# A DLRM tower: the first table's ids spread over the partitions by a TensorE matmul instead of by a DMA

## The chip, the cores and the metric

The kernel runs on one core of one Trainium2 chip. The metric is the device time of one execution in microseconds (us). Three runs of the kernel before gave 111.27, 111.71 and 111.81 us; their median is 111.71 us.

## The reference

The reference is the forward pass of a recommendation model's tower. There are 512 samples, 128 dense features each, and 26 embedding tables of 128 columns, of which nine have 1000 rows.

```python
e = jnp.stack([tbl_0[ids[:, 0]], ..., tbl_25[ids[:, 25]]], axis=1)        # 512 x 26 x 128
combined = jnp.concatenate([dense[:, None, :], e], axis=1)               # 512 x 27 x 128
inter = jnp.einsum('bfd,bgd->bfg', combined, combined)[:, iu, ju]         # the 351 pairs f < g
z = jnp.concatenate([dense, inter], axis=1)
h = jnp.concatenate([z, dense], axis=1)                                   # 512 x 607
h = jnp.maximum(h @ W_top1 + b_top1, 0.0)                                 # 512 x 512
h = jnp.maximum(h @ W_top2 + b_top2, 0.0)                                 # 512 x 256
y = h @ W_top3                                                            # 512 x 1
```

## The kernel before, in words

The samples form four tiles of 128. The program is written out by hand for each engine: every engine has its own list of instructions and executes it in order, and semaphores join the lists.

**The nine resident tables.** The nine tables of 1000 rows are read whole into SBUF and looked up by matmul. A table lies as 125 partitions with 8 rows (chunks) each. The 512 ids of a table are needed on all partitions. SyncE (one ACT-issued transfer for table 0) loads them with a DMA that writes the same 2 KB row to 128 partitions, `ids_wide`; ScalarE converts them to fp16, `ids16` (`convert_ids`, L531). VectorE compares them with each partition's eight row numbers, which gives eight one-hot matrices of 125x512 (`one_hot`, L641). The fp32 table is split into three bf16 parts: its upper half words, and the upper parts of what remains twice (`rest`, L653, and `low`, L658, in `subtract_upper`). TensorE sums 3 parts x 8 chunks = 24 matmuls of 512 columns for each table (`look_up`, L293); the last three tables go as two halves of 256 columns (L306). VectorE's order is: one-hots of table 0, split of table 0, one-hots of table 1, and so on. For table 0 the split comes in two halves.

**The other seventeen tables.** GpSimd fetches their rows with 68 indirect DMAs (4 tiles x 17 tables, L249), in groups of 4, 4, 4, 4 and 1 per tile, as soon as `ids_sb`, all ids by sample, has landed. TensorE transposes each group (`transposes`, L268) between other work, and ScalarE or VectorE copies it into `cols` (`copy_group`, L491): groups in PSUM bank 0 go to ScalarE, those in bank 1 to VectorE. A group is written (tile, number): (3, 4) is the last one and holds the last gather alone.

**Tail.** Per tile, TensorE computes the pair products (`gram_part`, L323), which need every group of the tile in `cols` (`wait_for_tile`); VectorE rearranges them; then come layers 1 to 3 (L354, L384, L393). Before the last tile's gram TensorE's list reads: layer 1 of tile 2, transposes (3, 3), transposes (3, 4), half of layer 2 of tile 2, `wait_for_tile(3)`, gram of tile 3.

**The start of the program.** TensorE waits for the identity matrix from GpSimd and then runs matmuls whose result nobody reads: 33 narrow ones (32x28, L403) and 7 wide ones (128x128, L399). Each of them is recorded as two MATMULs, as fp32 matmuls are in this trace. Only then does its list reach the first lookup, which waits for table 0 and for the one-hots. ScalarE first waits for GpSimd's `row_index` and then issues the DMA of table 0's ids (L545). SyncE's list issues `ids_sb` (L214), table 0 (two transfers, L226), the ids of table 1 (L219), table 1, and the dense features (L228); the ids of table j from 2 on are issued once `ids16_ready` has reached j - 1.

Of the kernel before, what the change touches and what calls it, by code (L numbers as in the profile page):

```python
# [34 lines left out]
F16 = mybir.dt.float16  # L35
I32 = mybir.dt.int32
# [4 lines left out]
P = 128  # L41
Q = 32
QUADS = P // Q
SLOTS = 32
# [5 lines left out]
WARM = 7  # L50
WARM_NARROW = 33
# [10 lines left out]
def dlrm_tower(nc, dense, ids, small_ids, small, tables, w1_dense, w1_pairs, w2, vectors, out):  # L62
    B, D = dense.shape
    F = len(small) + 1 + len(tables)
    TILES = B // P
    N1, N2 = w1_dense.shape[2], w2.shape[2]
    C1, C2 = N1 // P, N2 // P
    G = COLS
# [10 lines left out]
    with ExitStack() as ctx:  # L79
        def sb(name, shape, dt=F32):  # L80
            return ctx.enter_context(nc.sbuf_tensor(name, shape, dt))
# [4 lines left out]
        def sem(name):  # L86
            return ctx.enter_context(nc.semaphore(name))
# [4 lines left out]
        cols = sb("cols", [P, TILES, P, SLOTS])  # L92
# [4 lines left out]
        identity = sb("identity", [P, P])  # L97
# [3 lines left out]
        onehot = sb("onehot", [VP, HOTS, VC, TILES * P], BF16)  # L101
        ids_wide = sb("ids_wide", [P, 2, TILES * P], I32)
# [29 lines left out]
                         [layer_ps[:, 3, 0:HALF], layer_ps[:, 2, HALF:2 * HALF], layer_ps[:, 3, HALF:2 * HALF]]]  # L132
        h1_ps = [layer_ps[:, n // 2, n % 2 * P:(n % 2 + 1) * P] for n in range(C1)]
# [13 lines left out]
        wide_landed = [sem(f"wide_landed{j}") for j in range(RESIDENT)]  # L147
        ids16_ready = sem("ids16_ready")
# [106 lines left out]
        def _(pe):  # L255
# [144 lines left out]

            pe.wait_ge(identity_ready, 1)
            for _ in range(WARM_NARROW):
                pe.matmul(turned[0:Q, 1, 0, 0:G], identity[:, 0:Q], identity[:, 0:G], start=True, stop=True)  # L403
# [91 lines left out]
        def _(act):  # L495
# [31 lines left out]
            def convert_ids(j):  # L527
                act.wait_ge(wide_landed[j], 16)
                if j >= 2:
                    act.wait_ge(onehot_ready, VC * (j - 1))  # L530
                act.copy(ids16[:, j % 2, :], ids_wide[:, j % 2, :]).then_inc(ids16_ready, 1)  # L531
# [12 lines left out]
            act.wait_ge(row_index_ready, 1)  # L544
            act.dma_start(ids_wide[:, 0], small_ids[0:1, :].to_broadcast([P, TILES * P])).then_inc(wide_landed[0], 16)  # L545
            convert_ids(0)
# [41 lines left out]
        def _(dve):  # L588
# [71 lines left out]

            dve.memset(cols[:, 0, :, F:SLOTS], 0.0)
            dve.memset(cols[:, 1, :, F:SLOTS], 0.0)
            dve.wait_ge(row_index_ready, 1)
            dve.tensor_copy(row_number[:], row_index[:]).then_inc(row_number_ready, 1)
            dve.wait_ge(row_number_ready, 1)
# [85 lines left out]
```

## Time and profile before

| | |
|---|---|
| median of three runs | 111.71 us (111.27 to 111.81) |
| the profiled execution's own time | 111.27 us |
| its span in the profile | 109.4 us |
| TensorE matmul busy | 102.8 us, 94% |
| VectorE busy | 65.7 us, 60% |
| GpSimd busy | 66.3 us, 61% |
| ScalarE busy | 37.0 us, 34% |
| chain that ended last: TensorE, VectorE, DMA | 83%, 6%, 5% |
| share of the chain on the DMA `ids_wide` | 5% |

The span runs from the first to the last recorded instruction; 1.9 us of the execution's time lie around it. "PE" is TensorE's matmuls, "PEld" its weight loads, "DVE" VectorE, "ACT" ScalarE, "POOL" GpSimd, "SP" SyncE; a name with a q ("SPq", "ACTq") is that engine's issuing of DMAs. The chain that ended last is followed back from the last instruction to what released each step, so its pieces add up to the span.

### The profile page before, as it was taken

How to read it: one execution, taken by the hardware profiler on the slowest of the kernel's cores; microseconds unless marked ns; L12 is line 12 of the kernel's file. 1: busy time of each engine (PE TensorE's matmuls, PEld its weight loads, DVE VectorE, ACT ScalarE, POOL GpSimd, SP SyncE). 2: the span in 40 equal slices, each digit the busy share in tenths (PEclk: the TensorE clock that was granted, in tenths of full speed). 3: DMA queues.
4: the chain of work that ended last, by engine and by line, in shares of the span. 5: the costliest groups of instructions: out<-in, count | busy, mean ns of one | idle time of the engine just before them, and what ended most of it. 6: DMA issues, size and time to landing. Idle time of an engine off the chain costs nothing.

```text
span 109.4 us, 3868 instructions
## 1 busy us (share of the span) xinstructions
PE 102.8 (94%) x1700; PEld 78.5 (72%) x1700; DVE 65.7 (60%) x124; ACT 37.0 (34%) x63; POOL 66.3 (61%) x75
## 2 busy tenths in 40 slices
PE   4968999999999999999999998999999999898992
PEld 4952454545454546989978897989798989897980
DVE  4019999999999999999730380048014813218122
ACT  2221264525344443842430122525162254110330
POOL 2777777776777777777777677776777730000000
PEclk9999999999999999999999999999999999999999
DMA  2999999998968789972122212222222110000000
GB/s 39 229 316 271 271 284 261 238 245 186 229 177 236 176 279 320 219 234 57 48 54 48 54 48 66 63 51 54 54 52 75 49 48 6 6 0 6 0 0 1
DMA packets 5736, 13.81 MB, mean 126 GB/s; under 512 B 1844, under 2 KB 1844, under 8 KB 5720
## 3 DMA queue, kind: packets, MB, share of 16 engines
q1 hardware_dynamic: 3400, 8.85, 30.0%
q0 software_dynamic: 2176, 4.46, 16.7%
q10 hardware_dynamic: 144, 0.26, 1.4%
q8 instruction: 13, 0.21, 0.8%
q14 instruction: 3, 0.02, 0.1%
HBM read 13.57 MB, written 0.00 MB: 124 GB/s over the span
## 4 chain that ended last, share of the span: by engine, by line
PE 83%; DVE 6%; DMA 5%; issue 2%; ACT 2%; POOL 1%; POOLq 0%; DVEq 0%
PE gram L293 27%; PE layer_ps L354 13%; PE gram L323 11%; PE layer_ps L306 10%; PE layer_ps L384 6%; PE turned L268 6%; DMA ids_wide<-small_ids 5%; PE gram L306 5%; DVE onehot L641 2%; PE layer_ps L393 2%; DVE grams L626 1%; PE layer_ps L334 1%; DVE cols L491 1%; ACT ids L531 1%; DVE h L599 1%
## 5 line engine op out<-in xcount | busy, mean ns | idle before, releaser
L249 POOL DMA_INDIRECT rows<-table,ids_sb x68 | 65.5, 963 | 21.7 <-issue 20.4
L641 DVE TENSOR_SCALAR onehot<-ids,row_number 125x512 bf16<-125x512 f16 x72 | 23.3, 392 | 5.6 <-ACT ids L531 5.6
L491 ACT COPY cols<-turned 128x512 f32<-128x512 f32 (+1 forms) x14 | 13.1, 947 | 4.7 <-PE turned L268 4.7
L323 PE MATMUL gram<-cols 128*32 128x28 f32 x1024 | 12.9, 196 | 0.9 <-DVE cols L491 0.3
L323 PEld LDWEIGHTS gram<-cols 128*32 128x32 f32 x1024 | 11.0, 109 | 3.2 <-issue 2.1
L293 PE MATMUL gram<-onehot,table 125*128 125x512 bf16 x48 | 11.9, 379 | 1.2 <-DVE onehot L641 1.1
L491 DVE COPY cols<-turned 128x512 f32<-128x512 f32 (+1 forms) x6 | 5.7, 957 | 10.9 <-PE turned L268 10.9
L536 ACT COPY cols<-gram 128x512 f32<-128x512 f32 x6 | 6.4, 1065 | 16.6 <-PE gram L293 16.6
L354 PE MATMUL layer_ps<-pairs,w1p 126*128 126x128 f32 x96 | 11.8, 277 | 0.2 <-ACT pairs L525 0.2
L354 PEld LDWEIGHTS layer_ps<-pairs,w1p 126*128 126x128 f32 x96 | 11.2, 192 | 0.5 <-issue 0.4
L293 PE MATMUL gram<-onehot,rest 125*128 125x512 bf16 x48 | 11.4, 379 | 0.1
L653 DVE TENSOR_TENSOR rest<-table 125x1024 f32<-125x1024 f32 (+1 forms) x10 | 11.4, 1144 | 0.0
L293 PE MATMUL gram<-onehot,low 125*128 125x512 bf16 x48 | 11.3, 379 | 0.0
L658 DVE TENSOR_TENSOR low<-rest 125x1024 bf16<-125x1024 f32 (+1 forms) x10 | 11.1, 1120 | 0.3
L268 PE MATMUL turned<-identity,rows 128*128 128x128 f32 x68 | 10.4, 275 | 0.0
L614 DVE STREAM_TRANSPOSE grams<-gram 128x896 f32<-128x896 f32 x3 | 5.6, 1852 | 7.3 <-PE gram L323 7.3
L293 PEld LDWEIGHTS gram<-onehot,table 125*128 125x128 bf16 x48 | 4.7, 97 | 6.4 <-issue 2.8
L268 PEld LDWEIGHTS turned<-identity,rows 128*128 128x128 f32 x68 | 8.0, 141 | 1.5 <-issue 0.4
L293 PEld LDWEIGHTS gram<-onehot,rest 125*128 125x128 bf16 x48 | 4.6, 98 | 5.9 <-DVE rest L653 0.4
L293 PEld LDWEIGHTS gram<-onehot,low 125*128 125x128 bf16 x48 | 4.7, 98 | 5.7
L531 ACT CAST ids<-ids_wide 128x512 f16<-128x512 int32 x9 | 5.7, 636 | 8.6 <-DMA ids_wide<-small_ids 8.6
L384 PE MATMUL layer_ps<-h,w2s 128*128 128x128 f32 x64 | 8.3, 280 | 0.0
(57 smaller groups left out, 99.0 us busy)
## 6 DMA issues: line engine op xcount, KB each, us to landing
table<-table SPq DMA_DIRECT2D x9, 448.0 KB
ids_wide<-small_ids SPq DMA_DIRECT2D x8, 256.0 KB, 6.3
rows<-table,ids_sb POOLq DMA_INDIRECT x68, 5.4
w1p<-w_pairs SPq DMA_DIRECT2D x1, 756.0 KB
w1d<-w_dense SPq DMA_DIRECT2D x1, 512.0 KB, 5.8
w2s<-w SPq DMA_DIRECT2D x1, 512.0 KB, 10.0
table<-table SPq DMA_DIRECT2D x9, 52.0 KB
ids_wide<-small_ids ACTq DMA_DIRECT2D x1, 256.0 KB, 5.5
```

What stands on the lines that cost most here:

```text
L249: pool.indirect_dma_start(rows[:, t, n, :], None, tables[n], bass.IndirectOffsetOnAxis(ap=ids_sb[:, t, f - 1:f].bitcast(U32), axis=0)).the ...
L268: last = pe.transpose(turned[:, b, n, :], rows[:, t, f - RESIDENT - 1, :], identity[:])
L293: last = pe.matmul(found_ps[j % 2], part_of(j, part, c), onehot[:, j % HOTS, c, :], start=(part == 0 and c == 0), stop=(part == PARTS - 1 ...
L306: last = pe.matmul(found_half_ps[h][j - FULL], part_of(j, part, c), onehot[:, j % HOTS, c, h * HALF:(h + 1) * HALF], start=(part == 0 and ...
L323: last = pe.matmul(gram_rows[Q * k:Q * (k + 1), q, 0:G], one, one[:, 0:G], start=True, stop=True)
L354: return pe.matmul(h1_ps[n], weights[:, n * P:(n + 1) * P], rhs, start=start and n % 2 == 0, stop=stop, skip_group_check=True)
L384: last = pe.matmul(h2_ps[m], w2s[:, n, m * P:(m + 1) * P], h1[:, n, :], start=(n == 0), stop=(n == C1 - 1))
L491: copy(cols[:, t, :, f0:f0 + n].rearrange("d b f -> d f b"), turned[:, b, 0:n, :]).then_inc(group_copied[b], 1)
L531: act.copy(ids16[:, j % 2, :], ids_wide[:, j % 2, :]).then_inc(ids16_ready, 1)
L641: dve.tensor_scalar(onehot[:, j % HOTS, c, :], ids16[0:VP, j % 2, :], row_number[:, c:c + 1], None, ALU.is_equal).then_inc(onehot_ready, 1)
L653: dve.tensor_tensor(rest[0:VP, b, words], table_words[:, b, words], table_halves[:, b, upper], ALU.subtract).then_inc(rest_ready, 1)
L658: dve.tensor_tensor(low[:, b, words], rest[0:VP, b, words], rest_halves[:, b, upper], ALU.subtract).then_inc(low_ready, 1)
```

## The change

The ids of table 0 are loaded as one row of 512 on one partition (2 KB, `ids_first`), issued by ScalarE with no wait ahead of it. VectorE converts the row to fp16 and has also set a row of 128 ones. TensorE multiplies the ones (1x128) with the row (1x512), which writes the row to all 128 partitions of a PSUM bank (`spread_ps`). ScalarE copies this to `ids16`, with the conversion to fp16. The matmul stands after 14 of TensorE's narrow matmuls; of these there are 35 in all now, and 4 wide ones instead of 7. One of VectorE's two memsets of `cols` stands after its conversion. The ids of the other eight tables go the way they went.

```diff
-WARM = 7
-WARM_NARROW = 33
+WARM = 4
+WARM_NARROW = 35
+WARM_FIRST = 14
...
+        ids_first = sb("ids_first", [1, TILES * P], I32)
+        ids_first16 = sb("ids_first16", [1, TILES * P], F16)
+        ones16 = sb("ones16", [1, P], F16)
...
+        spread_ps = layer_ps[:, 0, :]
...
+            def warm_narrow(count):
+
+                for _ in range(count):
+                    pe.matmul(turned[0:Q, 1, 0, 0:G], identity[:, 0:Q], identity[:, 0:G], start=True, stop=True)
+
             pe.wait_ge(identity_ready, 1)
-            for _ in range(WARM_NARROW):
-                pe.matmul(turned[0:Q, 1, 0, 0:G], identity[:, 0:Q], identity[:, 0:G], start=True, stop=True)
+            warm_narrow(WARM_FIRST)
+            pe.wait_ge(ones16_ready, 1)
+            pe.wait_ge(first16_ready, 1)
+            pe.matmul(spread_ps, ones16[:], ids_first16[:], start=True, stop=True).then_inc(ids_spread, 1)
+            warm_narrow(WARM_NARROW - WARM_FIRST)
             keep_warm(WARM)
...
-            act.wait_ge(row_index_ready, 1)
-            act.dma_start(ids_wide[:, 0], small_ids[0:1, :].to_broadcast([P, TILES * P])).then_inc(wide_landed[0], 16)
-            convert_ids(0)
+            act.dma_start(ids_first[:], small_ids[0:1, :]).then_inc(wide_landed[0], 16)
+            act.wait_ge(ids_spread, 1)
+            act.copy(ids16[:, 0, :], spread_ps).then_inc(ids16_ready, 1)
             convert_ids(1)
...
+            dve.memset(ones16[:], 1.0).then_inc(ones16_ready, 1)
             dve.memset(cols[:, 0, :, F:SLOTS], 0.0)
-            dve.memset(cols[:, 1, :, F:SLOTS], 0.0)
             dve.wait_ge(row_index_ready, 1)
             dve.tensor_copy(row_number[:], row_index[:]).then_inc(row_number_ready, 1)
+            dve.wait_ge(wide_landed[0], 16)
+            dve.tensor_copy(ids_first16[:], ids_first[:]).then_inc(first16_ready, 1)
+            dve.memset(cols[:, 1, :, F:SLOTS], 0.0)
             dve.wait_ge(row_number_ready, 1)
             one_hot(0)
```

TensorE's list at the start of the program, before (output <- inputs, shape, and what an instruction waits for; `gram` holds the lookup's result):

```order
L403 MATMUL turned<-identity 32x28 [waits identity_ready]
L403 MATMUL turned<-identity 32x28 x32
L399 MATMUL turned<-identity 128x128 x7
L293 MATMUL gram<-onehot,table 128x512 [waits onehot_ready,table_landed0] x8
L293 MATMUL gram<-onehot,rest 128x512 [waits rest_ready]
```

TensorE's list at the same place after the change:

```order
L412 MATMUL turned<-identity 32x28 [waits identity_ready]
L412 MATMUL turned<-identity 32x28 x13
L418 MATMUL layer_ps<-ids_first16,ones16 128x512 [waits first16_ready,ones16_ready]
L412 MATMUL turned<-identity 32x28 x21
L407 MATMUL turned<-identity 128x128 x4
L301 MATMUL gram<-onehot,table 128x512 [waits onehot_ready,table_landed0] x8
L301 MATMUL gram<-onehot,rest 128x512 [waits rest_ready]
```

A wait now stands in the middle of the unread matmuls, and 21 narrow and 4 wide ones are queued behind it, ahead of the first lookup.

VectorE's list from its first instruction on, before:

```order
L661 MEMSET cols 128x128x5
L662 MEMSET cols 128x128x5
L664 CAST row_number<-row_index 125x8 [waits row_index_ready]
L641 TENSOR_SCALAR onehot<-ids16,row_number 125x512 [waits ids16_ready,row_number_ready]
L641 TENSOR_SCALAR onehot<-ids16,row_number 125x512 x7
```

VectorE's list from its first instruction on, after the change:

```order
L677 MEMSET ones16 1x128
L678 MEMSET cols 128x128x5
L680 CAST row_number<-row_index 125x8 [waits row_index_ready]
L682 CAST ids_first16<-ids_first 1x512 [waits wide_landed0]
L683 MEMSET cols 128x128x5
L657 TENSOR_SCALAR onehot<-ids16,row_number 125x512 [waits ids16_ready,row_number_ready]
```

The conversion of the row with its wait for the DMA has come in ahead of the second memset; the one-hots stand behind both, as they stood behind the memsets.

ScalarE's list at its start, before and then after:

```order
L545 DMA ids_wide<-small_ids 128x512 [waits row_index_ready]
L531 ACT_TABLE_LOAD
L531 CAST ids16<-ids_wide 128x512 [waits wide_landed0]
L531 CAST ids16<-ids_wide 128x512 [waits wide_landed1]
```

```order
L560 DMA ids_first<-small_ids 1x512
L562 ACT_TABLE_LOAD
L562 CAST ids16<-layer_ps 128x512 [waits ids_spread]
L547 CAST ids16<-ids_wide 128x512 [waits wide_landed1]
```

The DMA has lost its wait, and the table load stands between the DMA and the wait for the matmul, so it isn't behind that wait.

## Rows read from the trace of the kernel before

**Rows 1.** The chain that ended last, its first 15 us: start us, us, what.

```profile
1.59 5.47 DMA ids_wide<-small_ids
...
7.09 0.63 ACT ids L531
...
7.82 2.53 DVE onehot L641 x8
10.35 0.60 DVE rest L653
...
11.00 3.63 PE gram L293 x16
14.63 0.44 PE turned L259 x4
15.06 5.18 PE gram L293 x24
```

**Rows 2.** Timeline, 0 to 14 us: start, length, engine, line, tiles, count, idle time before.

```profile
0.74 0.38 SPq L214 DMA_DIRECT2D ids_sb<-ids  x1
...
1.17 0.92 SPq L226 DMA_DIRECT2D table<-table  x2
...
1.52 3.72 PE L403 MATMUL turned<-identity 128*32 128x28 f32 x66 [1.52 <-POOL identity L241]
1.59 0.39 ACTq L545 DMA_DIRECT2D ids_wide<-small_ids  x1
1.63 0.59 DVE L662 MEMSET cols<- 128x640 f32 x1
...
5.17 2.04 PE L399 MATMUL turned<-identity 128*128 128x128 f32 x14
...
8.32 2.55 PE L293 MATMUL gram<-onehot,table 125*128 125x512 bf16 x8 [1.11 <-DVE onehot L641]
```

**Rows 3.** DMA issues by line: KB each, us from issue to landing.

```profile
ids_wide<-small_ids ACTq DMA_DIRECT2D x1, 256.0 KB, 5.5
dense_sb<-dense SPq DMA_DIRECT2D x1, 256.0 KB, 8.1
ids_sb<-ids SPq DMA_DIRECT2D x1, 52.0 KB, 1.9
```

**Rows 4.** DMA queue of SyncE, 1.5 to 6.5 us: packets, MB, share of engines.

```profile
q1 hardware_dynamic: 386, 0.75, 53.6%
```

**Rows 5.** Timeline, 12 to 34 us: ScalarE's plain copy out of PSUM.

```profile
15.51 0.65 ACT L499 COPY dense_t<-turned 128x512 f32<-128x512 f32 x1
```

**Rows 6.** Line 399, 5.0 to 5.3 us, then 5.9 to 6.2 us: ns min/median/max.

```profile
L399 PE MATMUL turned<-identity x1: 583/583/583, 5.2 to 5.2; 128*128 128x128 f32 x1
...
L399 PE MATMUL turned<-identity x5: 274/275/276, 5.7 to 6.2; 128*128 128x128 f32 x5
```

**Rows 7.** Timeline, 0 to 14 us: two of GpSimd's gathers.

```profile
2.88 1.10 POOL L249 DMA_INDIRECT rows<-table,ids_sb  x1 [1.32 <-DMA ids_sb<-ids]
...
8.03 0.95 POOL L249 DMA_INDIRECT rows<-table,ids_sb  x1 [0.30 <-issue]
```

**Rows 8.** Line 249, 87.5 to 88 us: the last two gathers.

```profile
L249 POOL DMA_INDIRECT rows<-table,ids_sb x2: 940/942/944, 86.6 to 87.8; - x2
...
DMA to landing us min/median/max: 2.5/2.5/2.5
```

**Rows 9.** Line 268, 92.15 to 92.4 us: transposes (3, 3) and (3, 4).

```profile
L268 PE MATMUL turned<-identity,rows x4: 270/272/273, 91.9 to 92.2; 128*128 128x128 f32 x4
```

**Rows 10.** Timeline, 92.15 to 94 us: what stands ahead of the last gram.

```profile
92.33 1.10 PE L384 MATMUL layer_ps<-h,w2s 128*128 128x128 f32 x8
92.53 0.38 ACT L491 COPY cols<-turned 128x128 f32<-128x128 f32 x1 [1.20 <-PE turned L268]
92.58 1.03 DVE L491 COPY cols<-turned 128x512 f32<-128x512 f32 x1
...
93.76 0.42 PE L323 MATMUL gram<-cols 128*32 128x28 f32 x29 [0.33 <-DVE cols L491]
```

More of the change, by code:

```diff
@@ L147, in dlrm_tower @@
         wide_landed = [sem(f"wide_landed{j}") for j in range(RESIDENT)]
+        ones16_ready = sem("ones16_ready")
+        first16_ready = sem("first16_ready")
+        ids_spread = sem("ids_spread")
         ids16_ready = sem("ids16_ready")
```

## The prediction

> **What bounds the kernel now.** I read the chain of waits first. Its head is one transfer: the DMA that spreads table 0's ids is issued at 1.59 us and has landed 5.47 us later; then come ScalarE's conversion, eight one-hots and half of a split on VectorE, and from 11.00 us on nothing but TensorE [rows 1]. The 24 matmuls of table 0 end at 14.63; every later table takes 5.18 us for its 24 [rows 1], so TensorE is at its rate from then on. I looked at the timeline of the start next. TensorE's unread matmuls end at 7.21, it idles until 8.32, and the first eight lookups take 2.55 us, as long as the one-hots that feed them (2.53) [rows 1, 2]. So the head is set by the ids. At TensorE's own rate the 24 matmuls take (3.63 - 0.38)/15 = 0.217 us from start to start (0.38 is the length of one: 2.55 us less seven steps of 0.31) and 23 x 0.217 + 0.38 = 5.37 us in all; ending at 14.63 they behave as if they had started at 9.26. That is the number against which an earlier start counts.
>
> Last I looked for what else could be late once TensorE is early. GpSimd's 68 gathers run at their own pace from 2.88 us, when `ids_sb` has landed, to 87.84 [rows 7, 8]. The last one lands 2.5 us after its issue, at about 90.35 [rows 8]. It alone is group (3, 4), which TensorE transposes at 92.2 [rows 9]. That is a slack of only 1.8 to 1.9 us.
>
> **The change part by part.**
>
> *The row's DMA.* It loses the wait for `row_index`, so ScalarE issues it near 0.75 us, where SyncE's first DMA stands [rows 2]. The trace has no 2 KB load. The nearest rows are `ids_sb`, 52 KB in 1.9 us on a quiet start, and the spreading DMA, 256 KB in 5.5 us behind table 0's data [rows 3]. The row is issued before table 0 (1.17 us, rows 2), so I take 1.9 and a landing at 2.65; the ends are a landing at 2.0 (a smaller transfer with less to move than 52 KB) and 6.25.
>
> *VectorE's conversion of the row.* 512 elements on one partition. Not shown; bounds are a 512-element one-hot, 2.53/8 = 0.32, and ScalarE's conversion of the same data, 0.63 [rows 1]; VectorE's memset of 640 takes 0.59 [rows 2]. I take 0.6: 2.7 to 3.3. VectorE has finished the first memset and the row numbers by then. The second memset (0.59) slides behind it and ends at 3.9, before the ids arrive, so it costs nothing; it would cost 0.59 only if the ids arrived at once.
>
> *TensorE.* The 33 narrow matmuls take 5.17 - 1.52 = 3.65 us, 0.111 each [rows 2]; fourteen end at 3.07. TensorE then waits some 0.3 us, and the spreading matmul starts at 3.35 to 3.4. Its price at the low clock: the same wide matmul took 583 ns at 5.2 us and 275 ns at 5.9 [rows 6], the two levels 1.2 and 2.4 GHz, so for 512 columns I take twice 0.217 = 0.43 for the step and up to 0.65 until the result is there. What is queued behind the wait is 21 narrow (2.32 us) and 4 wide, 4/7 of the 1.87 us that seven take from first start to the place of an eighth (1.07). The first lookup can start at 3.35 + 0.43 + 2.32 + 1.07 = 7.17. The path through the warm-up work, not the ids, now decides the start.
>
> *ScalarE and the one-hots.* The copy out of PSUM costs what the dense one costs, 0.65 [rows 5]: 4.05 to 4.7. The table load stands ahead of the wait, beside the DMA, and is hidden. The one-hots run from 4.75 to 7.3 instead of 7.82 to 10.35, a gain of 3.1 us for VectorE, and all eight are nearly done when TensorE begins. Table 0 is there: SyncE's queue had moved 0.75 MB by 6.5 us, and `ids_sb` with table 0 are 0.55 MB in order [rows 4]; 256 KB less compete with it now. The first `rest` half is then ready at 7.9 and the lookup wants it at 8.9; both `low` halves at 9.8, wanted from 10.6. So table 0's 24 matmuls go at TensorE's rate: 7.17 + 5.37 = 12.54 instead of 14.63. **TensorE gains 2.1 us.** The dense features, wanted at 12.3, landed at 3.44 + 8.1 = 11.5 [rows 3]. VectorE works 4.9 us on each table against TensorE's 5.6, so it stays ahead.
>
> *Where part of it is lost.* TensorE would reach (3, 4) at 92.2 - 2.1 = 90.1, but the gather lands at 90.35. With a tenth for the wake-up and the weight load the transpose starts at 90.5. The half of layer 2 behind it (1.10 us) then runs from 90.65 to 91.75, and the gram of tile 3 can start at 91.8. Before, that gram started at 93.76, having waited 0.33 us for VectorE's copy of (3, 3) [rows 10]; that copy, moved 2.1 us forward, ends at 91.5 and no longer decides. Of the 0.3 to 0.4 us by which (3, 4) is late, most goes into the gap that this copy left. The gain is 93.76 - 91.8 = 1.95 us. From the last gram on, nothing changes.
>
> The profiled execution took 111.27 us, so it becomes 109.3. It was the fastest of the three runs; the median, 111.71, becomes 109.76, and **I predict 109.8 us.**
>
> *The rest.* 256 KB less is written by DMA, and the ids of table 2 are issued some 3 us earlier, as `ids16_ready` rises earlier. They go behind table 1 and the dense features in SyncE's queue, and nothing waits for them before 14 us. I count zero.
>
> **A rule against the trace.** GpSimd's first gather starts at 2.88 with VectorE idle and takes 1.10 us; at 8.03 one takes 0.95 beside the one-hots [rows 7]. Now the row's conversion and the memset lie beside the first gather. The Trainium skill, "SBUF — State Buffer", section "SBUF: two separate sides", says that VectorE's copies in a two-port mode lock GpSimd out of their shared port, so that it can't write gather descriptors. The trace doesn't show this beside one-hots, and no row has a converting SBUF copy of 512 beside a gather.
>
> **The rivals.**
>
> *B, the warm-up ends late: 110.4.* The clock rose in the middle of seven wide matmuls [rows 6]. Here TensorE stands idle in the middle of the warm-up for 0.3 us, and the matmul behind it uses one row of the array. If the clock stays low until the lookups, four wide ones cost 4 x 0.43 = 1.7 instead of 1.07, and the first two or three lookups 0.2 more each: 0.6 to 1.3 us, a gain of 0.8 to 1.5. A row that lands half a microsecond late (3.2) gives the same. For it: nothing shows how the clock takes such a gap. Against: TensorE idled 1.11 us before 8.32 and the lookups were at the high level. A rule bears on this: the Trainium skill, "TensorE: Matmul & The Clock Gate", Part 1, says that the activity monitor runs free of the kernel's start, so that the rise comes at other places in other executions.
>
> *C, the gathers are held up: 110.4.* If the conversion locks GpSimd out for its 0.6 us, all 68 gathers move back by it, since each follows the last, and the limit at (3, 4) moves with them: 1.95 - 0.6 = 1.35 us. This is what the rule on the shared port would give. Gathers of 0.95 beside one-hots speak against it.
>
> *D, the row lands late: 113 us, slower.* If the new transfer takes the 5.5 us of the old one, it lands at 6.25. All that stands behind TensorE's wait then follows: conversion, spreading matmul, 21 narrow and 4 wide make 4.5 us from landing to first lookup, so it starts at 10.8, 1.5 later than the 9.26 that counts before. The point from which this decides is a landing at 9.26 - 4.5 = 4.75 us. The old transfer's first neighbours in time were table 0's packets; the new one is issued before them, and `ids_sb` took 1.9.
>
> *E, no change.* A transfer that was hidden comes to light and eats the gain, the nearest being the dense features with 0.8 us of room.
>
> **How the numbers follow.** What a measurement here can tell from no change is 0.5%, 0.56 us. My forecast has 0.72, B 0.13, C 0.07, D 0.05, E 0.03. My forecast's own range is 109.3 to 110.2 (the limit by the gathers can shift by some tenths, since their issue isn't quite even). The range takes in most of B and all of C: 109.2 to 110.8. Faster by over 0.5%: 0.72 + 0.13 + 0.07 less a little of B, 0.90; within 0.5%: 0.05; slower: 0.05.
>
> **What the profile would show.** The row's DMA issued before 1 us and landed by 3; the spreading matmul at 3.1 to 3.5; one-hots from about 4.7; the first lookup at 7.0 to 7.3, no more waiting on one-hots, and 12.5 for the end of table 0. At 90 us TensorE waits a few tenths for the last gather, and the last gram starts at 91.8. A late clock shows as wide matmuls near 583 ns; a held gather as a first gather over 1.5 us long. I am wrong if the row lands after 4 us, if TensorE waits for a table or for the dense features in the first 20 us, or if the last gram starts before 91.5, which means that the gathers aren't the limit I take them for.

## The result and the profile after

The changed kernel takes 110.6 us in the median of 11 runs (109.71 to 111.2), the kernel before, in 11 runs, 111.27 (110.9 to 111.84). The ratio is 0.994, with a 95% interval of 0.9916 to 0.9965. The gain is real, 0.67 us, and a third of the 1.95 forecast; 110.6 lies inside the stated range, 109.8 was too low. In the experiments below, medians and ranges are over all executions, while the ratios, all against the kernel before in the same set, leave out executions more than 1.5% above the fastest of their kernel.

The profiled execution took 110.7 us with a span of 108.7. The page of the profile after, parts 1, 3 and 4:

```profile
span 108.7 us, 3869 instructions
...
PE 103.4 (95%) x1699; PEld 79.0 (73%) x1699; DVE 66.5 (61%) x126; ACT 37.3 (34%) x63; POOL 65.9 (61%) x75
...
q8 instruction: 13, 0.21, 0.9%
...
PE 91%; DVE 3%; issue 2%; ACT 1%; POOL 0%; POOLq 0%; DVEq 0%
```

The DMA is gone from the chain that ended last: from 1.52 to 53.38 us it is TensorE alone. The line on instructions (packets, MB, share) will matter below. The timeline of its start, 0 to 15 us (start us, length, engine, line, tiles, count, idle time before):

```profile
0.74 0.50 ACTq L560 DMA_DIRECT2D ids_first<-small_ids  x1
...
2.06 0.42 DVE L682 CAST ids_first<-ids_first 1x512 f16<-1x512 int32 x1 [0.29 <-DMA ids_first<-small_ids]
...
3.15 0.60 PE L418 MATMUL layer_ps<-ids_first,ones 1*128 1x512 f16 x1
...
3.69 2.44 PE L412 MATMUL turned<-identity 128*32 128x28 f32 x42
3.79 0.59 ACT L562 CAST ids<-layer_ps 128x512 f16<-128x512 f32 x1 [1.24 <-PE layer_ps L418]
...
4.49 2.48 DVE L657 TENSOR_SCALAR onehot<-ids,row_number 125x512 bf16<-125x512 f16 x8 [1.34 <-ACT ids L562]
...
6.06 2.08 PE L407 MATMUL turned<-identity 128*128 128x128 f32 x8
...
7.93 1.98 PE L301 MATMUL gram<-onehot,table 125*128 125x512 bf16 x8
```

The ids came earlier than forecast: the row is there at 2.06 us and the one-hots start at 4.49, against 7.82 before [rows 1]. TensorE's wait for the row cost nothing, since its fourteen narrow matmuls were still running: the row was converted at 2.48, and they ended at about 3.2. But the four wide unread matmuls took 2.08 us, and the first lookup starts at 7.93. The chain that ended last, at the places to compare with the kernel before (start us, us, what):

```profile
8.13 5.23 PE gram L301 x24
13.36 0.44 PE turned L267 x4
...
50.75 2.64 PE layer_ps L314 x24
...
64.44 0.92 PE gram L331 x56
...
66.42 0.49 PE layer_ps L342 x3
...
91.98 0.95 DVE cols L507
...
93.07 1.28 PE gram L331 x80
```

Table 0 ends at 13.36 instead of 14.63, 1.27 us earlier [rows 1], and at 50.75 the lead is still 1.26 (the same piece starts at 52.01 in the chain before). At the gram of tile 3 it is 0.69: 93.07 against 93.76 [rows 10]. So two parts of the forecast are missing: 0.8 of the 2.1 us at the start, and 0.6 among the grams. The first half of tile 1's gram, 64.44 to 66.42, took 1.98 us where it took 1.56 before, and that of tile 2 took 1.75 instead of 1.57. TensorE did not wait for the last gather.

### The profile page after: what moved, and what is told of

Read it like the earlier page. It is cut to its first block, busy times and chain, and to the rows that moved or that the text cites. A ratio compares the mean times of both kernels' runs of the same rounds, so it can differ in the third digit from the quotient of the medians.

```text
span 108.7 us, 3869 instructions
## 1 busy us (share of the span) xinstructions
PE 103.4 (95%) x1699; PEld 79.0 (73%) x1699; DVE 66.5 (61%) x126; ACT 37.3 (34%) x63; POOL 65.9 (61%) x75
## 4 chain that ended last, share of the span: by engine, by line
PE 91%; DVE 3%; issue 2%; ACT 1%; POOL 0%; POOLq 0%; DVEq 0%
PE gram L301 29%; PE layer_ps L362 14%; PE gram L331 12%; PE layer_ps L314 10%; PE layer_ps L392 6%; PE turned L276 6%; PE gram L314 5%; PE turned L412 4%; PE turned L407 2%; PE layer_ps L401 2%; DVE grams L642 1%; PE layer_ps L342 1%; DVE cols L507 1%; DVE h L615 1%; ACT cols L557 1%
## 5 line engine op out<-in xcount | busy, mean ns | idle before, releaser
L301 PE MATMUL gram<-onehot,table 125*128 125x512 bf16 x48 | 11.4, 381 | 0.0
L392 PEld LDWEIGHTS layer_ps<-h,w2s 128*128 128x128 f32 x64 | 7.6, 191 | 0.3 <-issue 0.2
```

What stands on the lines that cost most here:

```text
L301: last = pe.matmul(found_ps[j % 2], part_of(j, part, c), onehot[:, j % HOTS, c, :], start=(part == 0 and c == 0), stop=(part == PARTS - 1 ...
L392: last = pe.matmul(h2_ps[m], w2s[:, n, m * P:(m + 1) * P], h1[:, n, :], start=(n == 0), stop=(n == C1 - 1))
```

## The experiments

In all of them "the end of table 0" is the start of the piece "turned" behind its 24 lookups (L259 before, L267 after the change, a few lines off in some variants) in the chain, or the end of the 24th matmul in the timeline.

### Both kernels again

The changed kernel was profiled three times, in two further sets of runs.

> The changed kernel once more, unaltered, for a second profile. Theory T1 (in the changed kernel the unread matmuls stand on the path, and the moment at which TensorE's clock rises decides what they cost): median within 0.4 us of 110.6; in this profile the first lookup starts between 7.2 us (clock up by 6) and 7.95 (clock up only at about 8, as in the first profile). Theory T2 (the time lost between 64 and 94 us of the first profile, 1.27 - 0.69 = 0.6 us, belongs to the change): the gram of tile 1's first half again takes 1.98 us and of tile 2's first half 1.75 from its first matmul to the next stage, against 1.56 and 1.57 before. If it is scatter of the execution, other stretches are the long ones this time.

Measured: 110.36 us (4 runs, 110.3 to 110.46), ratio 0.9939 (0.9922 to 0.9955). Table 0 ended at 13.58, with the first eight lookups in 2.21 us. The first half of tile 1's gram took 1.68 us and not 1.98, but that of tile 2 took 1.75 again. So T2 holds for tile 2's and not for the larger loss in tile 1's.

> The changed kernel a third time, for a third profile and as the partner of the kernel with 39 narrow matmuls on the same chip. T1: the first lookup between 7.2 and 7.95 us, by where the clock rises; if it rises before 6 us here, table 0 ends by 12.6 and the execution is one of the fast ones, below 110. Median 110.3 to 110.6.

Measured: 110.91 us (12 runs, 110.28 to 111.55), ratio 0.9954 (0.9924 to 0.9984). The median lies above what was expected. Its profiled execution was among the longest, 111.52 us, with table 0's end at 14.44. Line 301 in it, 7.9 to 10.6 us (ns min/median/max, first and last start):

```profile
L301 PE MATMUL gram<-onehot,table x7: 380/634/635, 7.9 to 10.4; 125*128 125x512 bf16 x7
```

The lookups themselves ran at TensorE's lower level, 1.2 GHz, until past 10 us: 634 ns where such a matmul takes 379 at the upper. So the end of table 0 varies in this kernel from 13.36 to 14.44 by where the clock rises, and the longest of the three profiled executions, 111.52 us, is the one with the latest end. Between the other two, 110.7 with 13.36 and 110.3 with 13.58, the later parts decide.

> The kernel before once more, unaltered, for a second profile. T1: the clock may rise at another place, and the end of table 0's matmuls stays at 14.6 us within 0.1 all the same, because TensorE idles for 1.1 us before its first lookup. T2: the gram halves again take 1.56 and 1.57 us. Scatter: they take up to 2.0 here too.

Measured: 111.09 us (10 runs, 110.79 to 111.55), ratio 1.0002 (0.9984 to 1.002). Table 0's end came at 14.61, and the wide matmuls took 275 ns in the median, as in the first profile. The first halves of the grams of tiles 1 and 2 took 1.52 and 1.59. The old start is steady in these two profiles.

### Unread matmuls: on the path or not

```diff
-WARM = 4
+WARM = 8
```

> The changed kernel with 8 wide unread matmuls ahead of the first lookup instead of 4. T1 (this work is on the path): slower than the changed kernel by 4 x 0.22 = 0.9 us if the clock is up by then, by up to 4 x 0.43 = 1.7 if not: median 111.5 to 112.2, the first lookup at about 9. Rival (the path at the start goes through the ids and the tables, and unread matmuls are free, as my prediction's cap by the last gather would have it for the first tenths): within 0.2 of the changed kernel.

Measured: 111.47 us (10 runs, 110.48 to 112.52), ratio 1.0013 (0.9977 to 1.005), the unread work ending and the first lookup starting at 8.50. The median lies just under what was expected and well above the changed kernel's 110.36 (ratio 0.9939) in the same set. The unread matmuls are on the path. In this profile the clock rose among the eight, and table 0 ended at 13.84.

```diff
-WARM = 4
-WARM_NARROW = 35
+WARM = 0
+WARM_NARROW = 30
```

> The changed kernel with 30 narrow and no wide unread matmuls, so that TensorE's list reaches the first lookup at about 5.5 us. T1: lookups at the low clock (0.43 us from start to start) replace unread matmuls; with the clock rising near 8 us, five or six of table 0's 24 matmuls are done by then, and its end comes at about 12.1 instead of 13.36, so the median is about 109.4; the last gather, landed at 89.8 there, then is the next limit. Rival R1 (without wide unread matmuls the clock rises later or not in the first lookups): all 24 matmuls at 0.43 us end at 15.9 us, median 113. Rival R2 (the gain of the start does not reach the end, lost among the grams): median stays at 110.6.

Measured: 115.48 us (4 runs, 112.58 to 117.83), ratio 1.0188 (1.0126 to 1.0249). The start did what T1 said: first lookup at 5.76, at the low level, table 0's end at 12.28 behind the dense features' landing. Then the kernel lost all of it. Three stretches of its profile, which is of the execution of 117.22 us (us, then busy time of each engine with its count, TensorE's granted clock, DMA share, GB/s):

```profile
core 0: us, PE busy (x) PEld busy (x) DVE busy (x) ACT busy (x) POOL busy (x), PEclk, DMA share, GB/s
...
76.00:78.00 2.00, 0.04 (x5) 0.00 (x0) 0.00 (x0) 0.00 (x0) 1.64 (x2) 1.00 0.22 66
78.00:80.00 2.00, 1.80 (x40) 1.26 (x41) 0.25 (x1) 0.48 (x1) 1.39 (x3) 0.87 0.15 41
80.00:82.00 2.00, 2.00 (x11) 2.00 (x10) 0.13 (x1) 1.03 (x1) 1.70 (x2) 0.50 0.23 66
```

TensorE stood for 2.16 us in the middle of tile 2's gram (76.04 to 78.20 in the chain) and waited for nothing that the profile shows; two microseconds later its clock was granted at 0.50, the lower level. The same came again in tile 3's gram, with 2.50 us. None of the three expectations named this.

### What stops TensorE among the grams

All through both kernels the grams are broken by short gaps put down to "issue". The waits of the kernel before (who waited for whom: us in total, times, longest) have them in one row, that of TensorE's weight loads:

```profile
PEld gram L323 <- issue: 2.1, 10, 0.5
```

A gram half is 64 matmuls of 28 columns, recorded as 128 with as many weight loads, in 1.3 to 2 us; no other stage takes instructions so fast. The page shows 13 packets of instructions, 0.21 MB, so blocks of 16 KB. The short kernel had 36 TensorE instructions fewer ahead of the grams. The same number was therefore taken from the kernel *before*, where TensorE idles at that place anyway:

```diff
-WARM_NARROW = 33
+WARM_NARROW = 24
```

> The kernel before with 24 narrow unread matmuls instead of 33, which is 36 instructions fewer on TensorE (each narrow one is two weight loads and two matmuls), while its first lookup still waits for the one-hots at 8.3 us. Theory T3 (TensorE's instructions arrive in blocks of 16 KB; where the block borders fall among the grams decides how long it stands, and the 36 fewer of the kernel with the short warm-up moved them to a bad place): table 0 still ends at 14.6 us, but TensorE stands for over 2 us in the first half of tile 2's gram and again in the last tile's, median 113 to 118. Rival R3 (the two stops came from the early start or from the missing wide matmuls): no stop over 0.3 us, median within 0.3 of 111.1.

Measured: 117.18 us (4 runs, 114.74 to 118.84). Its chain among the grams of tiles 2 and 3:

```profile
76.15 1.18 PE gram L323 x68
77.33 1.03 issue
78.36 0.46 PE gram L323 x26
...
94.29 1.10 PE gram L323 x69
95.39 2.50 issue
97.89 0.53 PE gram L323 x22
98.42 2.01 PE layer_ps L384 x8
```

Stops of 1.03 and 2.50 us at the same two places, the first shorter than expected. Each of the four executions took at least 3.6 us more than the median of the kernel before beside them (111.12), by leaving out nine matmuls that nobody reads. R3 falls: this kernel has its seven wide ones, and its start was hardly early (table 0 ended at 13.91 instead of the 14.6 expected, as its ids landed at 6.53 in this execution); kernels below start earlier than that and have no such stop. So in these two kernels 36 instructions fewer ahead of the grams brought the stops.

The two traces also say what was under way. Each of the 13 packets of 16 KB on the queue of instructions can be found by its time. In the kernel with 24 narrow ones such a packet started at 75.97 and one at 95.26 us, and the one at 95.26 took 1.3 us; in the short kernel they started at 75.50 and 96.58. Each of the four stops began 0.1 to 1.4 us behind the start of a packet and ended 2.4 to 2.7 us behind it. That fits T3: TensorE stood until its next block was there. A packet alone brings no stop: one started at 65.95 in the kernel before, inside tile 1's gram, which went on with no gap over 0.1 us. Why some blocks come too late is not shown, and their borders were not moved apart from the count.

```diff
-WARM_NARROW = 33
+WARM_NARROW = 42
```

> The kernel before with 42 narrow unread matmuls instead of 33, which is 36 instructions more on TensorE, placed where it would idle until 8.3 us. T3 (the place of the block borders among the grams decides): the start stays (table 0 ends at 14.6 to 14.8), the stops among the grams move; with the borders further from the bad place found with 36 fewer, none is over 0.3 us, and the median is between 110.6 and 111.4. Rival (any shift of the borders by this much costs, since the kernel's counts were at a best point): median above 113.

Measured: 111.21 us (10 runs, 110.81 to 111.89), ratio 0.9983 (0.995 to 1.0017). In the other direction 36 instructions cost nothing that the median shows. From the end of table 0 to the start of tile 3's gram its profile took 94.38 - 14.68 = 79.70 us; the kernel before took 79.13 and 79.15 in its two profiles, the changed one 79.71, 79.43 and 79.61 in its three. So this stretch was 0.3 to 0.6 us longer after the change in every profile. But it is no fixed price of the changed list: a kernel shown below has the same number of TensorE's instructions in the same order and took 91.88 - 12.71 = 79.17. What the gaps cost moves by 0.6 us and more between kernels (the kernel without the last gather and with the full matmul, below, took 80.00) and by 0.3 between executions of one; what sets their place from one to the next is not shown.

### The same number of instructions, in less time

```diff
-WARM = 4
-WARM_NARROW = 35
+WARM = 0
+WARM_NARROW = 39
```

> The changed kernel with 39 narrow and no wide unread matmuls: the same number of TensorE instructions as in the changed kernel, but the ones behind the wait take 25 x 0.111 = 2.8 us instead of 4.4 to 4.5. T1 and T3: first lookup at about 6.45 us; with a clock rise near 8.1 table 0 ends at 12.6 instead of 13.4 to 13.6, no stop over 0.3 us among the grams, median 109.6 to 109.9. Rival R3 (no wide matmuls, so two stops of over 2 us as in the kernel with the short warm-up): median above 113. Rival R2 (a gain at the start is lost among the grams): 110.4.

Measured: 109.78 us (4 runs, 109.44 to 111.23), ratio 0.9839 (0.9794 to 0.9884). The first lookup started at 6.48, with no long stop among the grams. And here TensorE met the last gather. The timeline ahead of tile 3's gram:

```profile
91.22 0.33 PE L276 MATMUL turned<-identity,rows 128*128 128x128 f32 x1 [0.64 <-DMA rows<-table,ids_sb]
91.39 1.06 PE L392 MATMUL layer_ps<-h,w2s 128*128 128x128 f32 x8
...
92.39 1.29 PE L331 MATMUL gram<-cols 128*32 128x28 f32 x128
```

> The kernel with 39 narrow and no wide unread matmuls again. T1: faster than the changed kernel by 0.6 to 0.8 us, as nothing wide is left on the path: median 109.6 to 109.9. In its profile TensorE waits for the last gather near 90 us. Rival (the 109.78 of four runs was luck): level with the changed kernel.

Measured: 109.33 us (6 runs, 109.04 to 110.39), ratio 0.9839 (0.9787 to 0.989), on the same chip and beside the changed kernel's 110.91. Table 0 ended at 12.36. The 1.6 us gained on the changed kernel's median are twice what was expected. TensorE did not wait for the gather this time.

In a third kernel the 25 narrow ones behind the wait were cut to 8x8 outputs.

```diff
-            warm_narrow(WARM_NARROW - WARM_FIRST)
+            for _ in range(WARM_NARROW - WARM_FIRST):
+                pe.matmul(turned[0:8, 1, 0, 0:8], identity[:, 0:8], identity[:, 0:8], start=True, stop=True)
```

> As the kernel with 39 narrow ones, with the 25 unread matmuls behind the wait cut to 8x8 outputs: the same number of instructions in about 1.8 us instead of 2.8. T1 and T3: first lookup at 5.6 to 5.8 us, bound by table 0's landing and the one-hots, table 0's end at 12.2 to 12.3 with the dense features' landing just behind it, no long stop, median 109.2 to 109.6; the last group of gathers then comes near: it lands at 89.8 and is wanted at 90.2. Rival (8x8 matmuls don't keep the clock's rise where it was): lookups at 0.43 us until after 9 us, table 0's end after 13, median 110.4 or more.

Measured: 110.14 us (4 runs, 109.39 to 111.02). The first lookup started at 5.61, waiting for table 0, but the lookups stayed at the low level until nearly 11 us and table 0 ended at 13.54. In this profile it went as the rival said. That the small outputs did it is not shown: it is one profile, the one-row matmul stands ahead of them here too, and the lookups of the changed kernel's third profile stayed low almost as long. By its median (ratio 0.989, 0.9816 to 0.9964) this kernel is no better than the one with 39 narrow ones.

### Why the clock rose late: one row or chance

Three profiles of the changed kernel have their wide matmuls at 421 ns, against 275 in four of five profiles of kernels with the old start. The spreading matmul uses one row of the array, which has 128. It was made full: a 128x128 tile of ones, and the ids' row in partition 0 of a tile of zeros. VectorE's memset of that tile takes the place of its first one of `cols`, which moves behind the conversion.

```diff
-        ids_first16 = sb("ids_first16", [1, TILES * P], F16)
-        ones16 = sb("ones16", [1, P], F16)
+        ids_first16 = sb("ids_first16", [P, TILES * P], F16)
+        ones16 = sb("ones16", [P, P], F16)
...
+            dve.memset(ids_first16[:], 0.0).then_inc(first16_zeroed, 1)
...
-            dve.tensor_copy(ids_first16[:], ids_first[:]).then_inc(first16_ready, 1)
+            dve.wait_ge(first16_zeroed, 1)
+            dve.tensor_copy(ids_first16[0:1, :], ids_first[:]).then_inc(first16_ready, 1)
+            dve.memset(cols[:, 0, :, F:SLOTS], 0.0)
```

> The changed kernel with the spreading matmul over 128 rows: the ones are 128x128, the ids' row lies in partition 0 of a 128x512 tile that VectorE has set to zero. Theory T6 (a matmul that uses one row counts as idleness for the clock, and the warm-up starts over behind it): the clock now rises by 5.5 to 8 us instead of 8 to 11, the first lookup starts at 7.0 to 7.5, table 0 ends at 12.4 to 12.8, median 109.6 to 110.0, against 110.4 to 110.9 for the changed kernel. Rival R6 (the late rise was chance): its profile and its median are like those of the changed kernel, 110.4 to 110.9.

Measured: 109.42 us (6 runs, 109.1 to 110.3), ratio 0.983 (0.9783 to 0.9878). The changed kernel itself did not run in this set, but the intervals of its three ratios (0.9916 to 0.9984 taken together) lie wholly above. The start of its timeline:

```profile
3.15 0.61 PE L419 MATMUL layer_ps<-ids_first,ones 128*128 128x512 f16 x1
...
6.06 1.47 PE L408 MATMUL turned<-identity 128*128 128x128 f32 x8
...
7.37 1.89 PE L302 MATMUL gram<-onehot,table 125*128 125x512 bf16 x8
```

The spreading matmul takes as long as before (0.61), but the four wide ones take 1.47 us instead of 2.08, the first lookup starts at 7.37, table 0 ends at 12.71 and tile 3's gram starts at 91.88. These are nearly the numbers of the prediction (7.17, 12.54 and 91.8). The last one is near by luck: TensorE did not meet the last gather here, and the gram waited 0.33 us for VectorE's copy of (3, 3), as before the change.

> The kernel with 39 narrow and no wide unread matmuls, with the spreading matmul over 128 rows. T6: first lookup at 6.0 to 6.5 us, the lookups at the high level from the start or from the second on, table 0's end at 11.7 to 12.2 by the landing of the dense features; the last gather then limits it as in the first profile of the kernel with 39: median 108.9 to 109.3. R6: level with the kernel with 39 narrow ones, 109.3 to 109.8.

Measured: 109.22 us (6 runs, 109.06 to 109.33), ratio 0.9801 (0.9765 to 0.9837), the fastest kernel of the study by its median, though its interval overlaps that of the kernel with 39 narrow ones and the one-row matmul (0.9787 to 0.989). The first lookup started at 6.19, the first eight took 1.90 us at the upper level. Then TensorE waits for the last gather, as the timeline shows:

```profile
89.42 1.03 DVE L508 COPY cols<-turned 128x512 f32<-128x512 f32 x1
...
89.90 0.33 PE L277 MATMUL turned<-identity,rows 128*128 128x128 f32 x1 [0.67 <-DMA rows<-table,ids_sb]
...
90.07 1.07 PE L393 MATMUL layer_ps<-h,w2s 128*128 128x128 f32 x8
...
91.06 0.62 PE L332 MATMUL gram<-cols 128*32 128x28 f32 x50
```

The other way round, a one-row matmul that nobody reads was put among the unread ones of the kernel before, in two placings.

```diff
-            for _ in range(WARM_NARROW):
+            for i in range(WARM_NARROW):
+                if i == 14:
+                    pe.wait_ge(ones16_ready, 2)
+                    pe.matmul(layer_ps[:, 0, :], ones16[:], row16[:], start=True, stop=True)
```

> The kernel before with one matmul of 1 row by 512 columns, whose result nobody reads, after the fourteenth of its 33 narrow ones. T6: its wide unread matmuls, which take 275 ns from the third on in four of five profiles of kernels with the old start, take 421 ns as in the changed kernel, and the clock rises after 7.5 us. R6: 275 ns from the second or third on. The time says little, as TensorE has idle time there: 111 to 111.6.

> The same with the one-row matmul after the sixteenth narrow one, as a second draw of where the clock rises. T6: again 421 ns for the wide ones. R6: 275 ns.

Measured, one execution each: 111.88 and 111.42 us. Line 402 of the first, 5.8 to 9 us:

```profile
L402 PE MATMUL turned<-identity x14: 421/421/583, 5.8 to 8.8; 128*128 128x128 f32 x14
```

All fourteen are at the low level, as is most of the second's (3.06 us for the fourteen, where the kernel before takes 2.04). So the rise came late with the one-row matmul put in and early with it made full, as T6 said. Over all profiles, TensorE was still at the lower level at 7.3 us in ten of the eleven with a one-row matmul (the one with eight wide ones is the exception) and in two of the nine without. It isn't the whole, then: one profile of the old start, told of next, had the late rise with no such matmul, and one kernel with the full matmul (the last of the study) still had low lookups after 6.49 us (2.61 us for the first eight). Chance has a part; the one-row matmul makes the late rise the rule. By what the chip counts it so is not shown.

### Is the matmul needed, or only the earlier issue

```diff
-            act.wait_ge(row_index_ready, 1)
             act.dma_start(ids_wide[:, 0], small_ids[0:1, :].to_broadcast([P, TILES * P])).then_inc(wide_landed[0], 16)
```

> The kernel before, with only the wait for row_index taken from ScalarE's spreading DMA, which is then issued at 0.75 us instead of 1.59. It tells what part of the gain is the earlier issue. Theory T4 (half of it): the DMA lands near 6.2 instead of 7.06, the one-hots run from 7.0 to 9.6, table 0's end comes at 13.8 instead of 14.63, median 110.4, level with the changed kernel. Rival (the transfer's length is set by table 0's data beside it, and it lands at the same time): no change, 111.1. Rival (issued ahead of table 0 it lands by 4 us, as little is ahead of it): first lookup at 7.3 behind the unread matmuls, median 109.7.

Measured: 112.19 us (10 runs, 110.54 to 113.01), with a ratio of 1.0037 (0.9991 to 1.0083). So there is no gain; whether it is slower is unclear. The head of the chain did as T4 said, and the level of 110.4 did not follow: the ids landed by 6.18, and table 0 ended at 13.78. The profile is of the longest execution, 113.01 us, and shows what ate the gain there. The 256 KB now went beside `ids_sb`. The DMA issues of this kernel (KB, us to landing):

```profile
ids_wide<-small_ids ACTq DMA_DIRECT2D x1, 256.0 KB, 5.4
ids_sb<-ids SPq DMA_DIRECT2D x1, 52.0 KB, 5.0
```

`ids_sb` took 5.0 us instead of 1.9 [rows 3]. GpSimd's first gather started at 5.97 instead of 2.88 [rows 7], all 68 followed each other from there, and the last was issued at 90.75. Its timeline ahead of tile 3's gram:

```profile
90.75 0.94 POOL L249 DMA_INDIRECT rows<-table,ids_sb  x1 [0.30 <-issue]
...
93.35 0.33 PE L268 MATMUL turned<-identity,rows 128*128 128x128 f32 x1 [0.65 <-DMA rows<-table,ids_sb]
```

So in this execution the chain of gathers is the limit. The small row lets the ids come early without that: in the changed kernel `ids_sb` took 1.7 us and the last gather was issued at 87.28, half a microsecond before the old 87.84 [rows 8]. How the nine other executions, up to 2.5 us shorter, loaded `ids_sb` is not known.

### Is the last gather a limit

Two kernels leave out the last gather and transpose group (3, 4) from tile 2's rows, so tile 3's output is not the reference's; the third computes everything and has the transpose behind the first half of layer 2.

```diff
-                    for f in GROUPS[k]:
+                    for f in (GROUPS[k] if (t, k) != (TILES - 1, NG - 1) else ()):
...
+                src = t if (t, k) != (TILES - 1, NG - 1) else t - 1
```

> The kernel with 39 narrow ones, without the last of the 68 gathers: group (3, 4) is transposed from tile 2's rows of that table instead, so the output of tile 3 is not the reference's. Theory T5 (the last gather is the limit once the start is fast, as the prediction had it): TensorE no longer waits 0.64 us at 90.6 us, the gram of tile 3 starts 0.3 to 0.6 earlier, median 109.2 to 109.5. Rival (the gather isn't the limit, as VectorE's copy of (3, 3) stands as late): within 0.15 us of the kernel with 39 narrow ones.

Measured: 110.39 us (4 runs, 109.19 to 110.43). In the profile the clock rose late (first eight lookups 3.45 us), table 0 ended at 13.38, and TensorE was not early enough to meet a gather. It says nothing on the last gather.

> The kernel with 39 narrow ones and the 128-row spreading matmul, without the last gather: group (3, 4) is transposed from tile 2's rows, so tile 3's output is not the reference's. T5 (the last gather is the limit once the start is fast): TensorE does not wait 0.67 us near 89.9; the gram of tile 3 starts at 90.7 to 90.8 (behind VectorE's copy of (3, 3), which ends at 90.45, and layer 2) instead of 91.06, median 108.7 to 109.0 against 109.2. Rival (no limit): level, 109.1 to 109.3.

Measured: 109.33 us (6 runs, 108.98 to 110.36). That is no gain on the 109.22 of the kernel with the gather, which ran in another set, and not the 108.7 to 109.0 of T5.

```diff
-            transposes(3, 4)
             layer2(2, [0], range(C1))
+            transposes(3, 4)
```

> The same kernel with all gathers, and the transpose of (3, 4) moved behind the first half of layer 2 of tile 2, so that TensorE computes while the gather lands. T5: half of layer 2 runs from 89.2 to 90.3, the transpose at 90.3, ScalarE's copy until 90.9, the gram from 91.0: median 109.0 to 109.2, at most 0.1 us gained, since the copy now stands behind it. Rival (ScalarE's copy behind the transpose waits for ScalarE's other work): slower by 0.1 to 0.3.

Measured: 109.58 us (6 runs, 109.17 to 110.25), ratio 0.9861 (0.9824 to 0.9898), against 0.9841 (0.9798 to 0.9885) beside it; the gram waited 0.51 us for ScalarE's copy, which stands behind the transpose. The copy started as soon as the transpose was done, so it did not wait for other work of ScalarE, as the rival had it; it just stands on the path. In both profiles of this last set the first lookup started at 6.49 and TensorE reached group (3, 3) at 89.9 to 90.0, later than in the kernel with 39 narrow ones and the full matmul, and met no gather. So the wait of 0.64 to 0.67 us is seen in two profiles of fast kernels, and the kernel without the gather isn't faster than the one with it. What the wait costs in the median was not shown.

## Why the prediction was right or wrong

**The bound of the kernel before, and the arithmetic of the start.** Right. The ids' DMA was the head, and an earlier start counts against 9.26 us: with the full matmul, where the lookups ran at the upper level, 7.37 gave an end at 12.71, and 7.37 + 5.37 is 12.74.

**The row's DMA, conversion, copy, one-hots.** Right, and on the safe side: landed by 2.06 instead of 2.65, conversion 0.42 instead of 0.6, copy 0.59 instead of 0.65, one-hots at 4.49 instead of 4.75. That spared TensorE the forecast wait of 0.3 us, so the spreading matmul started at 3.15 instead of 3.35; the one-hots came early to no use, since TensorE's own list was later, as said.

**The price of what is queued behind the spreading matmul: the step that failed.** The prediction took four wide matmuls at 1.07 us, a mean over seven of which only the first ran low, since the clock had risen by about 5.7 us. They took 1.87 to the first lookup (2.08 with the last one's length). Term by term the sum became 3.15 + 0.54 + 2.37 + 1.87 = 7.93 instead of 3.35 + 0.43 + 2.32 + 1.07 = 7.17, so the 0.8 on the wide ones is the miss. With the full spreading matmul they took 1.31 (6.06 to 7.37): some 0.6 of the 0.8 goes with the late clock, and the rest is that a mean over seven is too low for the first four, which hold the slow ones. In one profile the lookups ran low as well, and their 24 took 6.51 us instead of 5.37. The sign that the prediction gave for a late clock, wide matmuls near 583 ns, was misread from [rows 6]: 583 is the first one's, and the ones behind it take 421 at the lower level. The sum assumed that the clock would rise where it had risen. It named the one-row matmul as a danger and gave it, as rival B, 0.13. The gain of 0.8 to 1.5 us that B forecast at the start is what two profiles show (1.27 and 1.05 at the end of table 0); the third shows 0.19. Of B's two causes it is the second: TensorE did not idle in the warm-up, and the matmul on one row of 128 makes the late rise the rule. The same spreading with 128 rows gives 109.42 us, a ratio of 0.983 where the changed kernel has 0.994 to 0.995.

**"Nothing else changes" between 14 and 90 us: the second miss.** The prediction carried TensorE's gain unchanged over the grams. In the three profiles 0.3 to 0.6 us were lost there, in gaps that the kernel before also has. The prediction put this at nothing and did not read the gaps as something that moves. They do: the stretch from the end of table 0 to tile 3's gram took between 79.13 and 79.71 us in the profiles compared above, and 80.38 and 83.32 with 36 instructions fewer. With the start's gains of 1.27, 1.05 and 0.19 us, tile 3's gram began at 93.07, 93.01 and 94.05 instead of 93.76, which is the small gain of the medians.

**The limit by the last gather.** It exists, as the faster kernels' waits of 0.64 and 0.67 us and the kernel with the late `ids_sb` show, but the changed kernel never reached it, so it wasn't what cut the gain. The prediction also had it 0.5 us too late: the last gather was issued at 87.28 instead of 87.84, since the first started 0.14 earlier and fewer of them were long. Even the kernel with the full spreading matmul did not meet it.

**C, the gathers held up.** It did not come about: the first gather took 1.10 us beside VectorE's memset, as it had with VectorE idle, and the last came earlier. But its case was not put to the test. The row's conversion ended at 2.48, before the first gather started at 2.74, so no run here shows what the rule of the Trainium skill ("SBUF — State Buffer", "SBUF: two separate sides") would do to a gather beside such a copy. **D and E** did not occur: TensorE waited for no transfer in the first 20 us.

**The level and the range.** 109.8 was reckoned from 111.71, the median of three runs; the eleven runs of the kernel before have 111.27, and the same gain of 1.95 from there is 109.3. That 110.6 lies inside the range owes something to this, and to the range's taking in most of B.

**The rule on the clock.** With the same program the clock rose at other places in other executions, and the end of table 0 came at 13.36, 13.58 and 14.44. The Trainium skill, "TensorE: Matmul & The Clock Gate", Part 1, has the monitor free-running, with the place of the rise varying from run to run. The traces agree. What makes the difference between the two kernels is that the kernel before had 1.11 us of idle time behind its warm-up [rows 2], which took up such scatter, and the changed kernel has none.

## What to carry to other kernels

When a wait is removed at the start, ask what the warm-up work behind it now costs at the *low* clock, because work that filled idle time has become the path. Broadcasting a row by a matmul is cheap and early, but try it with all 128 rows (zeros but for one): here TensorE's clock then rose earlier, and that was worth more (a ratio of 0.983 instead of 0.994) than the change itself. And before adding or dropping instructions on an engine that later runs hundreds of tiny matmuls, keep the count and compare, or look for "issue" gaps among them: here 36 fewer cost at least 3.6 us.

## What the runs showed of the hardware

- A matmul on one row of the array among the warm-up ones went with a late rise of TensorE's clock from 1.2 to 2.4 GHz: wide unread matmuls took 421 ns instead of 275 in five of the six profiles with it, and in one of the six without it (kernels that have such wide ones).
- With 25 unread matmuls of 8x8 outputs behind the one-row one, the lookups ran at the low level until nearly 11 us, in one profile.
- TensorE can stand for want of instructions, as far as two traces show it. In the kernel before less 36 instructions it stood 1.03 and 2.50 us inside grams, in the short kernel 2.16 and 2.50, and went on 2.4 to 2.7 us after a packet of 16 KB had started on the queue of instructions. After the stops of over 2 us its clock was granted at 0.50, which made them dearer than their length: eight matmuls of layer 2 took 2.01 us instead of 1.09.
- With a 256 KB spreading DMA issued on another queue in the same moment, a 52 KB transfer took 5.0 us instead of 1.9 (one profile); with a 2 KB row in its place it took 1.7. The row itself, whose load no row before had shown, was converted from 2.06 us on, 1.3 us after its issue.
